# A routed expert network on one core: token rows loaded later, weights loaded among the input groups, one-hots ahead of pace tables, identity matmuls at the first transposes

**Trace summary.** One profiled execution on the slowest core, in us unless ns is written; L12 is line 12 of the kernel. 1 busy time (PEld: TensorE's weight loads), 2 busy tenths in 40 slices (PEclk: granted clock), 3 DMA queues, 4 the chain that ended last, 5 costly groups with the idle time before them and its releaser, 6 DMA issues.

```text
span 535.7 us, 12073 instructions
## 1 busy us (share of the span) xinstructions
PE 480.8 (90%) x3905; PEld 457.0 (85%) x3906; DVE 314.6 (59%) x490; ACT 313.2 (58%) x595; POOL 222.7 (42%) x351
## 2 busy tenths in 40 slices
PE   7937499999999999999999999999999999983364
PEld 2217499999999999999999999999999999983353
DVE  3688745477346744764377444853774763434866
ACT  5734664575547755854478446845875754458353
POOL 5000524465445444654345444653544653431300
PEclk9968599999999999999999999999999999996559
DMA  8569608215111241151112311151111137543208
GB/s 274 232 228 310 209 21 311 84 50 195 54 55 39 76 159 44 54 196 49 49 39 78 157 49 49 39 209 46 39 39 39 55 124 239 172 117 98 78 27 288
DMA packets 27872, 62.55 MB, mean 117 GB/s; under 512 B 3024, under 2 KB 19920, under 8 KB 26576
## 3 DMA queue, kind: packets, MB, share of 16 engines
q1 hardware_dynamic: 20384, 42.03, 22.5%
q0 software_dynamic: 6912, 18.88, 11.2%
q10 hardware_dynamic: 560, 1.44, 1.0%
HBM read 44.78 MB, written 13.37 MB: 109 GB/s over the span
## 4 chain that ended last, share of the span: by engine, by line
PE 78%; DVE 8%; DMA 6%; ACT 3%; issue 2%; POOLq 1%; SPq 1%; POOL 0%; DVEq 0%; ACTq 0%
PE bank L1145 19%; PE bank L1149 19%; PE bank L1146 19%; PE bank L1172 6%; PE bank L1173 6%; PE bank L1174 6%; DMA stage<-in_w 3%; PE bank L1157 3%; DVE room L1028 2%; DMA rows<-in_x,take_row 1%; DMA stage<-pair_rows 1%; POOLq L53 1%; SPq L355 1%; ACT stage L654 1%; DMA pair_rows<-y_both,put_now 1%
## 5 line engine op out<-in xcount | busy, mean ns | idle before, releaser
L611 ACT ACTIVATE bank<-bank,packed_sb 128x256 f32<-128x256 f32 x280 | 113.4, 445 | 161.0 <-PE bank L1149 147.8
L1145 PE MATMUL bank<-h1T_rounded,ring 128*128 128x256 f32 x560 | 139.1, 282 | 0.7 <-DVE h1T_rest L928 0.7
L1146 PE MATMUL bank<-h1T_rounded,ring 128*128 128x256 f32 x560 | 138.9, 281 | 0.0
L508 POOL DMA_INDIRECT pair_rows<-y_both,put_now x70 | 90.9, 1299 | 56.4 <-DVE y_both L955 30.9
L928 DVE TENSOR_TENSOR h2T_rest<-bank,h2T_rounded 128x512 fp32r<-128x512 f32 x70 | 47.7, 690 | 103.8 <-ACT h2T_rounded L614 102.9
L1145 PEld LDWEIGHTS bank<-h1T_rounded,ring 128*128 128x128 f32 x560 | 105.5, 188 | 1.3 <-issue 1.1
L1146 PEld LDWEIGHTS bank<-h1T_rounded,ring 128*128 128x128 f32 x560 | 105.3, 188 | 0.0
L1149 PE MATMUL bank<-h1T_rest,ring 128*128 128x256 f32 x560 | 89.3, 282 | 0.0
L492 POOL DMA_INDIRECT rows<-in_x,take_now x72 | 71.3, 990 | 41.2 <-POOL take_now L488 30.2
L1172 PE MATMUL bank<-ring,h2T_rounded 128*128 128x256 f32 (+1 forms) x280 | 83.0, 296 | 4.0 <-issue 4.0
L928 DVE TENSOR_TENSOR h1T_rest<-bank,h1T_rounded 128x512 fp32r<-128x512 f32 x70 | 48.3, 692 | 60.7 <-ACT h1T_rounded L614 60.6
(11 more groups left out here) (217 smaller groups left out, 712.4 us busy)
## 6 DMA issues: line engine op xcount, KB each, us to landing
stage<-in_w SPq DMA_DIRECT2D x8, 2048.0 KB, 7.6
slot<-in_xT SPq DMA_DIRECT2D x8, 512.0 KB, 9.6
ring<-ring SPq DMA_DIRECT2D x1, 4096.0 KB, 17.9
room<-in_x SPq DMA_DIRECT2D x8, 512.0 KB, 11.0
room<-pair_rows SPq DMA_DIRECT2D x4, 1024.0 KB, 5.6
stage<-pair_rows SPq DMA_DIRECT2D x4, 1024.0 KB, 5.4
out<-room SPq DMA_DIRECT2D x8, 512.0 KB, 4.3
rows<-in_x,take_now POOLq DMA_INDIRECT x72, 2.8
```

The lines of the kernel that those rows point to most:

```text
L508: nc.gpsimd.indirect_dma_start(pair_rows, bass.IndirectOffsetOnAxis(ap=put_now[h][:, 0:1].bitcast(U32), axis=0), y[h][:, :], None).then_in ...
L611: last = nc.scalar.activation(part, part, ACT.Relu, bias=bias[:, bass.ds(e * MK + (2 * b + m), 1)])
L1145: PE.matmul(dst, rounded, part, start=(k == 0), stop=False)
L1146: PE.matmul(dst, rest, part, start=False, stop=False)
```

**Timings so far.**

| | us |
|---|---|
| three runs, median | 536.38 (536.01 to 537.21) |
| the profiled execution, its own time | 537.73 |
| its span, first to last instruction | 535.7 |
| PE busy | 480.8 (90%) |
| DVE busy | 314.6 (59%) |
| ACT busy | 313.2 (58%) |
| POOL busy | 222.7 (42%) |
| share of the chain that ended last: PE | 78% |
| the same: DVE, DMA, ACT | 8%, 6%, 3% |

**Task.**

```
xn     = rms_w * (x * rsqrt(mean(x*x) + eps))
gate_w = softmax(xn @ wg_W + wg_b + (cond @ gg_W + gg_b))
topk_w, topk_i = top_k(gate_w, 2)
out_e  = relu(relu(x @ W1[e] + b1[e]) @ W2[e] + b2[e]) @ W3[e] + b3[e]
y      = sum over the two chosen e of topk_w * out_e
out    = x + clip(round(y / i_scale), -128, 127) @ q_weight.T * w_scale * i_scale + bias
```

**Change tried.** Nothing that is computed changes. The edits are:

1. SP: expert 0's weights come in four pieces of 512 KB, one behind each of the last four x groups, with a semaphore each (`piece_in`); ACT waits for the piece it rounds.
2. SP: the ring copy and its waits stay first; then `put_ready` and the load of expert 1; then SP waits until four tiles' rows are gathered (64 in place of 32), and only then issues the token rows. The loop's count of `expert_in` is adapted.
3. POOL: no wait for the token rows at turn 0. `add_bias` is left out of the two peeled turns; in the loops a wait for the token rows stands before it, behind the gather of the turn; the two left out come at the end, after the last turn's scatter.
4. ACT makes the row one-hots of n = 2 only; those of n = 3 go to DVE (`rows_of(3)`).
5. DVE: `pace_of_tiles` and the two masks move from before `tiles_of(1)` into turn 0, behind `all_rows`. The order is then `tiles_of(1)`, the subtraction, `tiles_of(2)`, `features(0, 0)`, `tiles_of(3)`, `rows_of(3)`.
6. PE: identity matmuls, each `keep_busy(n)` being n of 128 x 128: 6 before the first gate matmul, 5 behind `tables(0)`, 6 behind `tables(1)`, 4 between the two halves of tile 0's transposes and 8 behind them. The wait for `extra_ready` comes behind those.

```
+        piece_in = [sem(f"piece_in{n}") for n in range(EC)]
@@ SP
+                if g >= NX - EC:
+                    piece = g - (NX - EC)
+                    sp.dma_start(raw_chunk(piece), w[:, piece * CH:(piece + 1) * CH]).then_inc(piece_in[piece], 16)
-            load_expert(0, 0)
-            sp.wait_ge(expert_in[0], 16)
-            sp.sem_inc(raw_ready, FILL)
             sp.wait_ge(gateT_turned, NX)
             sp.wait_ge(chunks_done, EC)
             sp.dma_start(ring[:, SLOT:2 * SLOT].bitcast(F32), ring[:, 0:SLOT].bitcast(F32)).then_inc(side_copied, 16)
+            sp.wait_ge(side_copied, 16)
+            sp.sem_inc(raw_ready, FILL)
+            sp.sem_inc(chunks_rounded, EC)
+            sp.sem_inc(chunks_done, EC)
+            sp.wait_ge(put_ready, 1)
+            load_expert(1, 1)
+            sp.wait_ge(expert_in[1], 16)
+            sp.sem_inc(raw_ready, FILL)
+            for h in range(2):
+                sp.wait_ge(gathered[h], 64)
             for g in range(NX):
                 sp.dma_start(x_tok[...], x[g * TG:(g + 1) * TG, :]...).then_inc(tok_in, 16)
-            ...
-                sp.wait_ge(gathered[h], 32)
-            load_expert(1, 1)
@@ POOL, turn
-                    pool.wait_ge(tok_in, 16 * NX)
                 if not last:
                     gather(tile, n + 2)
-                if n < FULL:
+                if not isinstance(tile, int) and n < FULL:
+                    pool.wait_ge(tok_in, 16 * NX)
                     add_bias(tile, n)
...
+                if last:
+                    for c in range(PEEL):
+                        add_bias(0, c)
@@ ACT
-                    act.wait_ge(raw_ready, EC)
+                    act.wait_ge(piece_in[g - 5], 16)
@@ DVE
                 if isinstance(tile, int) and n == 0:
                     all_rows()
+                    pace_of_tiles()
+                    V.tensor_tensor(by_ce(is_first[:, :]), e_of, over_e(which[:, 0, :]), ALU.is_equal)
+                    step(V.tensor_tensor(by_ce(is_second[:, :]), e_of, over_e(which[:, 1, :]), ALU.is_equal))
...
-            pace_of_tiles()
+            tiles_of(1)
             V.tensor_tensor(by_ce(prob[:, :]), by_ce(prob[:, :]), over_e(top[:, :]), ALU.subtract
                             ).then_inc(logits_ready, 1)
-            (the two masks)
-            tiles_of(1)
+            tiles_of(2)
             features(0, 0)
-            tiles_of(2)
             tiles_of(3)
+            rows_of(3)
@@ PE
+            keep_busy(6)
             pe.wait_ge(wgf_ready, 1)
...
             tables(0)
+            keep_busy(5)
             tables(1)
+            keep_busy(6)
-            pe.wait_ge(extra_ready, 1)
...
-            transpose_rows(0, 0)
+            transpose_rows(0, 0, 4)
+            keep_busy(8, p_l3)
+            pe.wait_ge(extra_ready, 1)
             turns(pe, turn)
```

More of the change, by code:

```diff
@@ L369, in _ @@
                              x[g * TG:(g + 1) * TG, :].rearrange("(c p) h -> p c h", p=P)).then_inc(tok_in, 16)
-            sp.wait_ge(side_copied, 16)
-            sp.sem_inc(chunks_rounded, EC)
-            sp.sem_inc(chunks_done, EC)
-            sp.wait_ge(put_ready, 1)
-            for h in range(2):
-                sp.wait_ge(gathered[h], 32)
-            load_expert(1, 1)
-            sp.wait_ge(expert_in[1], 16)
-            sp.sem_inc(raw_ready, FILL)
             with sp.Fori(1, E // 2) as turn:
@@ L382, in _ @@
                     load_expert(2 * turn + slot, slot)
-                    sp.wait_ge(expert_in[slot], 16 * turn + 16)
+                    sp.wait_ge(expert_in[slot], 16 * turn + 16 * slot)
                     sp.sem_inc(raw_ready, FILL)
@@ L589, in _ @@
             act.wait_ge(slots_ready, 1)
-            for n in range(2, 4):
-                for c in range(HC):
-                    last = nc.scalar.activation(onehot_r[n][:, c // 2, :, c % 2], each_r[:, :, 0], ACT.Square, scale=-1.0,
-                                                bias=slot_high[:, (n - 2) * HC + c:(n - 2) * HC + c + 1])
-                last.then_inc(distances, 1)
-                act.wait_ge(distances, n - 1)
-                nc.scalar.activation(onehot_r[n], onehot_r[n], ACT.Relu, scale=-1.0, bias=one_e[:, 0:1]
-                                     ).then_inc(rows_high, 1)
+            for c in range(HC):
+                last = nc.scalar.activation(onehot_r[2][:, c // 2, :, c % 2], each_r[:, :, 0], ACT.Square, scale=-1.0,
+                                            bias=slot_high[:, c:c + 1])
+            last.then_inc(distances, 1)
+            act.wait_ge(distances, 1)
+            nc.scalar.activation(onehot_r[2], onehot_r[2], ACT.Relu, scale=-1.0, bias=one_e[:, 0:1]
+                                 ).then_inc(rows_high, 1)
             def expert(tile, n):
@@ L1038, in by_ec, with keep_busy @@
                 return ap[:, :].rearrange("p (c e) -> p e c", e=E)
-            def keep_busy(n):
+            def keep_busy(n, dst=p_t0):
                 for _ in range(n):
-                    PE.matmul(p_t0[:, 0:P], ident[:, :], ident[:, :], start=True, stop=True)
+                    PE.matmul(dst[:, 0:P], ident[:, :], ident[:, :], start=True, stop=True)
             pe.wait_ge(ident_ready, 1)
@@ L1108, in tables @@
                 pe.wait_ge(tokens_ready, n + 1)
-                if n >= 2:
-                    pe.wait_ge(rows_high, n - 1)
+                if n == 2:
+                    pe.wait_ge(rows_high, 1)
+                elif n == 3:
+                    pe.wait_ge(rows_ready, 3)
                 for c in range(HC):
@@ L1151, in layer, with transpose_rows @@
                         last.then_inc(done, 1)
-            def transpose_rows(tile, n):
+            def transpose_rows(tile, n, busy=0):
                 for h in range(2):
+                    if h and busy:
+                        keep_busy(busy, p_l3)
                     pe.wait_ge(gathered[h], 16 * (tile + n + 1))
```

2 lines of the change are left out of this document (removed).

**Outcome.** Change in run time: -0.61%.

The changed kernel takes 533.51 us (median of 7 runs, 532.76 to 534.51), the kernel before takes 536.64 beside it (7 runs, 535.98 to 539.13). The ratio is 0.9939, with an interval of 0.9923 to 0.9954: 3.3 us less, between 2.5 and 4.1. The forecast was 5.9 less (530.5 us); the time lies within the range of 528.0 to 534.3.

The account below looks back on a forecast made before the run. PE is busy throughout 107 to 480 us, so gains must come in the head before layer 2 of tile 0: 1.5 + 4.4 = 5.9 us off the median 536.38 gives 530.5 us, range 528.0 to 534.3.

Parts of the forecast that it names:

- the mark: Start of layer 2 of tile 0 on PE, 70.92 us before; forecast 66.5, with layer 1 starting at 60.8.
- Edit 1: Head: expert 0's weights among the x groups start ACT's chunks sooner; 1.5 us gained, ends 1.0 and 2.43.
- First six identity matmuls: Before the first gate matmul, in PE's waits for x groups 0 and 1: effect 0, ends 0 and 2 us.
- Rival D: Head: PE's blocks, not weights, set it, gain the lower end or less; 531.4 us; chance 0.05 shared with no change.
- The gather: Tile 0's rows: each issue 1.46 us, second half landing 3.3 later at 58.75, not 5.62 later at 60.78.
- The clock: Layer 1 of tile 0 runs at full clock, PE's pauses staying under a microsecond: 2.95 us instead of 5.26.
- Rival A: Layer 1 of tile 0: clock falls anyway, 5.26 us, all of the 4.4 us gone, 535.0 us; chance 0.13.
- term 4.4: Layer 2 of tile 0 starts 4.4 us sooner (70.92 to 66.5), before the head's 1.5 is counted.
- Moved work: DVE's pace tables and masks, about 3.3 us, moved into turn 0: cost taken as 0, or 0.9 without cover.
- Token rows, "I take 0": Loads moved behind the fourth tile's gather, landing at 93; 2.7 us of cover before DVE needs tile 1's scatter: cost 0.
- Rival C: Token rows land too late for POOL's scatter of tile 1; at 200 GB/s 2 us slower, 538; chance 0.04.
- The base: The 5.9 us gain was subtracted from the median 536.38; the profile's 537.73 lay 1.35 above the median.

Follow-up runs that it names:

- second profile of before: The kernel before, unchanged, profiled once more: 536.37 us, span 534.3.
- old order: The changed kernel with pace_of_tiles and both masks again ahead of tiles_of(1), features(0, 0) ahead of tiles_of(2), tile 3's rows on ACT: 538.34 us, ratio 1.0019.
- before + token rows later: The kernel before with only SP's new order and POOL's later wait for the token rows, two add_bias at the end: 538.82 us, ratio 1.0029.
- before + identity matmuls: The kernel before with only the 29 added identity matmuls and the wait for extra_ready behind them: 537.70 us, ratio 1.0011.
- scatter first: The changed kernel with add_bias and its wait for the token rows behind the scatter in POOL's turn, not ahead: 531.23 us, ratio 0.9892.

**Why the prediction was right, and where it was off.**

The direction and the mechanism at the mark were right, and a cost behind it was put at nothing; the gain is 3.3 where 5.9 was forecast. Two errors offset each other in part: the mark moved 0.87 more than forecast, and 2.2 were given back behind it.

- **Edit 1**, forecast 1.5, ends 1.0 and 2.43. At the routing it is 2.16 in the pair of first profiles, 1.40 against the second profile of before, and 1.7 to 1.8 by experiment. ACT's idle went as said. The term holds, as well as one profile of each can tell. Rival D's sum is not what its words give: the lower end, 1.0, with 4.4 makes 536.38 - 5.4 = 531.0, not 531.4.
- **First six identity matmuls**, 0: holds (routing at 30.77 without, 30.92 with them).
- **The gather**, forecast issue 1.46 and landing 3.3 behind the second one, at 58.75: measured 1.54 and 3.27. It begins 2.15 sooner than on the forecast's scale (51.51 against 53.66), so the landing at 56.62 is 58.77 there. Beside `tiles_of` the issues are longer, 1.54 against the 1.18 and 0.97 of the old order: 0.36 and 0.57 more, less than one of its operations of 0.89, and short of the 1.93 of the earlier trace rows, which would have put the landing at 59.7. From the start of the first issue to the landing it is 5.11 us in the changed kernel and 4.5 with the old order (51.44 to 52.93 + 3.0). The Trainium skill ("SBUF — State Buffer", "Who interferes with whom") has a VectorE operation with two SBUF inputs contend with a GpSimd operation that reads SBUF. The trace agrees in direction (1.54 against 0.97 to 1.18), and not with the strictest reading that the prediction had set beside it.
- **The clock**, forecast full through layer 1 in 2.95: measured 2.93. Rival A did not come true; its mechanism is real, and comes with the old order on DVE. The prediction read 5.26 against 2.96 as the ratio of half clock to full; it is 1.78, and the identity matmuls of the earlier trace rows have 0.41 against 0.22.
- **Layer 1's start and the mark**, forecast 60.8 and 66.5; with the true 2.15 of the head 58.65 and 64.35, measured 58.71 and 64.15. POOL's counts, due as the last release but one, end at 56.74 and release nothing; the chain shows PE's own identity matmuls ahead of layer 1, which the prediction had priced at 0.15. The term 4.4 measured 4.6 in the pair of profiles and 4.05 against the second profile of before.
- **Moved work**, 0: no wait for `paced` or the masks shows on PE in the changed kernel.
- **Token rows, "I take 0"**: this is the step that failed. It cost PE 2.2 us. The loads were due to go out at 82.4 and to be down at 93, 10.8 us at 387 GB/s. They went out at 81.74 and were down at 97.42, 15.7 us. The windows of the changed kernel show why:

```profile
82.00:84.00 2.00, 2.00 (x19) 2.00 (x18) 0.01 (x1) 1.28 (x3) 0.14 (x1) 1.00 0.52 154
84.00:86.00 2.00, 2.00 (x19) 2.00 (x18) 1.44 (x3) 1.62 (x5) 0.00 (x0) 1.00 1.06 374
...
94.00:97.50 3.50, 3.50 (x32) 3.50 (x31) 0.69 (x1) 2.59 (x6) 0.00 (x0) 1.00 1.14 409
```

  From 86 to 94 the rate is 341 to 362. Between 81.74 and 97.42 the queues moved 5.3 MB, not 4.2. Of this 4.9 went by the hardware queue of the SP loads, so 0.7 MB of expert 2's load, which SP issues at 89.53, moved beside the last token rows, where the prediction had all of it queue behind them. The other 0.4 went by POOL's queue (tile 4's gather, issued from 87.27 on, is the larger part). At 387 GB/s these 5.3 MB would be 13.7 us; of the 2.0 that are left the first two microseconds, at 154 GB/s, explain 1.2, and rates under 387 for most of the rest. The scatter, due at 99.6, was down at 103.39, 3.8 later, and was wanted at 101.1 (103.59 less the 2.49 of idle), 1.2 earlier than the 102.3 of the prediction, since the mark had moved further. 2.7 - 3.8 - 1.2 = -2.3: that is near DVE's idle of 2.49, and PE lost 2.2 by it. Rival C had named place and mechanism; what was wrong was to keep it out of the sum. That its arithmetic for 280 GB/s has the landing at 97.4 is luck: the rate over these 15.7 us was 340, with 1.1 MB more to move.
- **The base.** The prediction took the 1.35 us between profile and median off, as if it had nothing to do with the change. The two profiles of before differ by as much, and they do so in the head and in layer 1 of tile 0, the very places that the change shortens (0.76 and 0.54). So an execution like the first gains up to 1.3 more by the change than one like the second; that the median's 1.35 lay there is not shown.

The sum, step by step, in the first pair of profiles: 5.9 forecast, + 0.87 as the mark moved 6.77, - 2.2 given back = 4.6, and 4.2 at the last layer 2. Against the second profile of before it is 1.3 less, 3.25, and 2.95 at the last layer 2. Measured are 3.3, from 2.5 to 4.1.

Left open: how much of the 1.3 counts in the median, and the tail. From the last layer 2 on it took 55.0 to 57.4 us in the kernels compared, which hides differences of under a microsecond between single executions. In the last 50 us the mean granted clock was 0.67 and 0.70 in the two profiles of before and 0.70 in that of the changed kernel; no experiment was made on it.

**What to carry to other kernels.**

When a bulk load is moved out of the way of a small urgent one, follow it to its new place: its wait goes into some queue, and what stands behind it there (here a scatter of another tile) is what it costs; put the work that does not need the load ahead of the wait. Edits that each remove one of several near-simultaneous releases can show nothing alone: here two parts applied alone were no gain or a loss, and one part taken back turned the whole change into a loss, so they have to be costed as a set. And take a second profile of the kernel that a forecast is built on, and ask in which stretch the two differ before subtracting a gain from one of them. Count what is given back from start to start of the same operations, since a list of waits leaves short ones out.

**What the runs showed that I had not expected.**

- With the same issues (1.18 and 0.97 us), the second half of a gather lands after 3.0 us with the queues free (before + token rows later) and after 6.8 beside the 4.2 MB of token rows (before + identity matmuls).
- The token rows needed 2 us to come to their rate: 154 GB/s in the first two microseconds, 341 to 409 after. Expert 2's load, issued 1.7 us behind their last issue, put 0.7 MB through before they were down.
- The clock fell to half where PE's waits since the thirty identity matmuls were 1.36 us at most, without the added ones, and stayed full over a wait of 2.36 us between such matmuls.
- A scatter issued while the token rows were moving landed 8.1 us after its issue (scatter first), where the one issued after they had landed took 2.6.
- The routing starts between 30.86 and 31.59 in kernels whose head is the same, and at 32.32 and 33.08 in two executions of one kernel. Only the tail varied more, from 55.0 to 57.4 us.
